# Convolution taps of a two-direction state-space layer: x taken from PSUM, all four taps of B and C on ScalarE

**Profile.** The page is one execution under the profiler, slowest core; times in us unless marked ns, Lnnn a source line. Parts: engine busy times, 40 slices in busy tenths (PEclk is TensorE's granted clock), DMA queues, the critical chain, the costliest instruction groups (busy, mean ns, idle before and its releaser), DMA issues.

```text
span 6399.8 us, 86358 instructions
## 1 busy us (share of the span) xinstructions
PE 5764.9 (90%) x29244; PEld 2475.8 (39%) x29244; DVE 5064.3 (79%) x10232; ACT 4078.0 (64%) x8996; POOL 3928.1 (61%) x2909
## 2 busy tenths in 40 slices
PE   6999987997999997899799999789979999978987
PEld 1222225664322222566432222256642222225664
DVE  7888827997788882799788888289968888828995
ACT  1888775664287877566428787656642878865654
POOL 1888873553198887355319888645531988864543
PEclk7999998997799999899779999889977999999997
DMA  2555540000155554000015555300002555530000
GB/s 56 108 113 113 109 98 15 1 1 1 42 116 113 113 111 88 15 1 1 1 47 119 113 112 112 79 15 1 1 1 54 115 111 115 112 75 2 1 1 14
DMA packets 80936, 386.58 MB, mean 60 GB/s; under 512 B 20328, under 2 KB 33520, under 8 KB 39024
## 3 DMA queue, kind: packets, MB, share of 16 engines
q0 software_dynamic: 46080, 335.56, 24.8%
q1 hardware_dynamic: 34416, 45.50, 2.7%
HBM read 10.86 MB, written 8.39 MB: 3 GB/s over the span
## 4 chain that ended last, share of the span: by engine, by line
PE 65%; DVE 21%; ACT 6%; DMA 3%; issue 2%; POOL 2%; SPq 0%; ACTq 0%; POOLq 0%; DVEq 0%
PE PS L545 14%; PE PS L572 13%; PE PS L522 12%; DVE SM L1253 5%; DVE AR L1356 5%; PE PS L774 3%; PE PS L647 2%; PE PS L680 2%; DMA XH<-AR 2%; DVE XT L1452 2%; PE PS L701 2%; PE PS L677 2%; PE PS L682 1%; ACT AR L905 1%; ACT AR L867 1%
## 5 line engine op out<-in xcount | busy, mean ns | idle before, releaser
L867 ACT ACTIVATE AR<-PS,SM 128x512 f32<-128x512 f32 x4096 | 2486.3, 689 | 826.3 <-PE PS L572 795.0
L1253 DVE TENSOR_REDUCE SM<-PS 128x1 f32<-128x512 f32 x4096 | 2529.1, 681 | 373.3 <-PE PS L522 372.2
L522 PE MATMUL PS<-KST,QST 96*128 96x512 f16 x3072 | 1295.9, 425 | 21.1 <-issue 17.8
L1071 POOL TENSOR_TENSOR AR<-AR 128x2048 f32<-128x2048 f32 x304 | 1181.2, 3886 | 60.9 <-ACT AR L867 36.8
L1071 POOL TENSOR_TENSOR XH<-XH,AR 128x2048 f32<-128x2048 f32 x304 | 1180.2, 3882 | 58.7 <-ACT AR L867 34.4
L572 PE MATMUL PS<-QST,KST 98*128 98x512 f16 x3072 | 1135.6, 384 | 69.6 <-ACT AR L867 68.8
L545 PE MATMUL PS<-AR,XT 128*32 128x512 f32 x8192 | 1092.7, 605 | 16.2 <-ACT SM L852 14.8
L1356 DVE SCALAR_TENSOR_TENSOR AR<-AR,ConvW 128x128 f32<-128x128 f32 x1536 | 659.0, 494 | 67.5 <-ACT AR L905 55.1
L572 PEld LDWEIGHTS PS<-QST,KST 98*128 98x128 f16 x3072 | 287.8, 97 | 1068.8 <-ACT AR L867 879.1
L1088 POOL TENSOR_SCALAR AR<-AR,ConvW 128x128 f32<-128x128 f32 x512 | 304.6, 607 | 520.2 <-ACT AR L903 520.1
L522 PEld LDWEIGHTS PS<-KST,QST 96*128 96x128 f16 x3072 | 303.6, 99 | 575.3 <-DVE SM L1253 376.0
(11 more groups left out here) (236 smaller groups left out, 8859.6 us busy)
## 6 DMA issues: line engine op xcount, KB each, us to landing
AR<-AR POOLq DMA_DIRECT2D x160, 1024.0 KB, 7.0
XH<-AR POOLq DMA_DIRECT2D x160, 1024.0 KB, 7.0
KST<-AR SPq DMA_DIRECT2D x96, 128.0 KB, 2.4
QST<-QS SPq DMA_DIRECT2D x288, 32.0 KB, 1.9
X<-x SPq DMA_DIRECT2D x16, 512.0 KB, 8.2
out<-AR SPq DMA_DIRECT2D x4, 2048.0 KB, 6.4
SM<-QS SPq DMA_DIRECT2D x96, 32.0 KB, 1.8
QST<-MR SPq DMA_DIRECT2D x48, 4.0 KB, 1.7
```

What stands on the lines that cost most here:

```text
L522: mm(PS[:, c % NM, :], QST[t % 3][0:QROWS, h, 128 * qs:128 * qs + 128], KST[0:QROWS, h, kg * 512:kg * 512 + 512], start=True, stop=True).t ...
L867: A(PR[:, (t * NK + kt) % SLOTS, h, :], PS[:, SCORES + (t * UNITS + u) % NS, :], ACT.Exp, scale=SC[:, 2:3]).then_inc(probs_ready, 1)
L1071: g_.tensor_tensor(ACCP[t % 2], ACCP[t % 2], probs, ALU.add).then_inc(pool_added, 1)
L1253: v.tensor_reduce(MX[t % 2][:, h * 4 + qs, kg:kg + 1], PS[:, PLACE["max", t, n] % NM, :], AX.X, ALU.max).then_inc(wide_done, 1)
```

**Old kernel.**

- time, median of 3 runs: 6395.22 us (6393.79 to 6404.27)
- the profiled execution's own time: 6401.78 us
- its span: 6399.8 us
- PE busy: 5764.9 us (90%)
- DVE busy: 5064.3 us (79%)
- ACT busy: 4078.0 us (64%)
- POOL busy: 3928.1 us (61%)
- stretch 1160 to 1560 us, mostly this layer: PE 326.33, DVE 358.72, ACT 224.15, POOL 176.21 of 400.00 us busy
- `taps` on DVE (L1356), whole span: 659.0 us in 1536 steps, mean 494 ns

**Task.**

```python
zxbcdt = x @ in_proj
z, xbc, dt = jnp.split(zxbcdt, [D_INNER, D_INNER + CONV_DIM], axis=-1)
xp = jnp.pad(xbc, ((0, 0), (K - 1, 0), (0, 0)))
conv = sum((xp[:, i:i + l, :] * conv_w[:, i] for i in range(K))) + conv_b
xbc = jax.nn.silu(conv)
xh, Bm, Cm = jnp.split(xbc, [D_INNER, D_INNER + D_STATE], axis=-1)
...
y = _ssd(xh, dt, A, Bm, Cm) + xh * D[None, None, :, None]
yg = y.reshape(b, l, D_INNER) * jax.nn.silu(z)
...
h_f = _mamba3(x, fwd_...)
h_b = _mamba3(x[:, ::-1, :], bwd_...)[:, ::-1, :]
return h_f + h_b
```

**Patch.** ScalarE no longer copies the bank to SBUF. It makes all four taps of B and C from PSUM, four instructions of 128 columns, and then the first tap of x, two instructions as before. GpSimd has only the two additions left. VectorE reads the other taps of x from PSUM instead of SBUF. TensorE issues `front_z` right after `front`, ahead of `log_decays` and `y_turn`, and `y_turn`, which writes into the bank, waits for the six steps of `taps`.

```diff
-        XB = [ar([3, 131]) for _ in range(2)]
...
-        F_PE, F_ACT, F_DVE = 2, 7, 10
+        F_PE, F_ACT, F_DVE = 2, 8, 10
...
-        BC_STEPS = 4
+        BC_STEPS = 2
...
                     pe.wait_ge(b_dve[d], n * B_DVE + 6)
                     if not last:
-                        pe.wait_ge(f_act[d], (n + 1) * F_ACT + 5)
+                        pe.wait_ge(f_dve[d], (n + 1) * F_DVE + 6)
...
                     ssd(n, d)
                     if left > d:
                         front(n + d + 1, ahead)
+                        front_z(n + d + 1, ahead)
                     if left > 0:
                         log_decays(n + 1, d)
                     y_turn(n, d, left == 0)
-                    if left > d:
-                        front_z(n + d + 1, ahead)
                     y_out(n, d)
...
                 def front(n, d):
                     act.wait_ge(f_pe[d], n * F_PE + 1)
                     act.wait_ge(f_dve[d], n * F_DVE)
-                    A(XB[d].rearrange("p f l -> p (f l)"), PS[:, 4 * d, 0:393], ACT.Copy).then_inc(f_act[d], 1)
+                    for k in range(4):
+                        o = 262 + (k if d == 0 else 3 - k)
+                        A(BP[d][:, k, :], PS[:, 4 * d, o:o + 128], ACT.Identity, scale=ConvW[:, d, 2, k:k + 1],
+                          bias=ConvB[:, d, 2:3] if k == 0 else 0.0).then_inc(f_act[d], 1)
                     o = 0 if d == 0 else 3
-                    A(BP[d][:, 3, :], PS[:, 4 * d, 262 + o:390 + o], ACT.Identity, scale=ConvW[:, d, 2, 0:1], bias=ConvB[:, d, 2:3]).then_inc(f_act[d], 1)
-                    A(BP[d][:, 2, :], PS[:, 4 * d, 265 - o:393 - o], ACT.Copy, scale=ConvW[:, d, 2, 3:4]).then_inc(f_act[d], 1)
                     for f in range(2):
                         A(U[d][:, f, :], PS[:, 4 * d, 131 * f + o:131 * f + o + 128], ACT.Identity,
                           scale=ConvW[:, d, f, 0:1], bias=ConvB[:, d, f:f + 1]).then_inc(f_act[d], 1)
...
                 def taps_bc(n, d):
-                    pool.wait_ge(f_act[d], n * F_ACT + 3)
-                    for k in range(2):
-                        o = k + 1 if d == 0 else 2 - k
-                        g_.tensor_scalar(BP[d][:, k, :], XB[d][:, 2, o:o + 128], ConvW[:, d, 2, k + 1:k + 2], None, ALU.mult).then_inc(bc_conv[d], 1)
-                    pool.wait_ge(bc_conv[d], n * BC_STEPS + 2)
+                    pool.wait_ge(f_act[d], n * F_ACT + 4)
                     two = lambda k: BP[d][:, k:k + 2, :].rearrange("p k l -> p (k l)")
                     g_.tensor_tensor(two(0), two(0), two(2), ALU.add).then_inc(bc_conv[d], 1)
-                    pool.wait_ge(bc_conv[d], n * BC_STEPS + 3)
+                    pool.wait_ge(bc_conv[d], n * BC_STEPS + 1)
                     g_.tensor_tensor(U[d][:, 2, :], BP[d][:, 0, :], BP[d][:, 1, :], ALU.add).then_inc(bc_conv[d], 1)
...
                 def taps(S, n, d):
 
-                    dve.wait_ge(f_act[d], n * F_ACT + 5)
+                    dve.wait_ge(f_act[d], n * F_ACT + 6)
                     for k in range(1, 4):
                         o = k if d == 0 else 3 - k
                         for f in range(2):
                             if k > 1:
                                 S.settle(S.n - 1)
-                            S.did(v.scalar_tensor_tensor(out=U[d][:, f, :], in0=XB[d][:, f, o:o + 128], scalar=ConvW[:, d, f, k:k + 1], in1=U[d][:, f, :],
+                            S.did(v.scalar_tensor_tensor(out=U[d][:, f, :], in0=PS[:, 4 * d, 131 * f + o:131 * f + o + 128], scalar=ConvW[:, d, f, k:k + 1], in1=U[d][:, f, :],
                                                          op0=ALU.mult, op1=ALU.add))
```

More of the change, by code:

```diff
@@ L1355, in taps @@
                                 S.settle(S.n - 1)
-                            S.did(v.scalar_tensor_tensor(out=U[d][:, f, :], in0=XB[d][:, f, o:o + 128], scalar=ConvW[:, d, f, k:k + 1], in1=U[d][:, f, :],
+                            S.did(v.scalar_tensor_tensor(out=U[d][:, f, :], in0=PS[:, 4 * d, 131 * f + o:131 * f + o + 128], scalar=ConvW[:, d, f, k:k + 1], in1=U[d][:, f, :],
                                                          op0=ALU.mult, op1=ALU.add))
                 def silus(S, n, d):
-                    dve.wait_ge(f_act[d], n * F_ACT + 7)
+                    dve.wait_ge(f_act[d], n * F_ACT + 8)
                     S.did(v.scalar_tensor_tensor(out=V3[d][n % 2], in0=TH[d][:, 0:2, :], scalar=1.0, in1=U[d][:, 0:2, :], op0=ALU.add, op1=ALU.mult))
@@ L1368, in silu_z @@
                     dve.wait_ge(b_dve[d], (n - 1) * B_DVE + 6)
-                    dve.wait_ge(f_act[d], n * F_ACT + 6)
+                    dve.wait_ge(f_act[d], n * F_ACT + 7)
                     S.did(v.scalar_tensor_tensor(out=SZ[d], in0=TZ[d], scalar=1.0, in1=PS[:, 4 * d + 1, 0:DI], op0=ALU.add, op1=ALU.mult))
```

**Estimate beforehand.** The prediction took each half (7.13 us) to be bound by ScalarE's front, the copy of y and TensorE's work behind it; about 0.28 us more in some 252 halves gave +70 us, so 6465 us, between 6390 and 6515 us.

**After the run.** The kernel now needs 2.2% more time.

The changed kernel takes 6540.98 us (6539.19 to 6541.94, 4 runs) where the kernel before took 6395.61 us in the same comparison: a ratio of 1.0224, with a 95% interval of 1.0207 to 1.0242. It is slower by 145 us, twice the forecast of 70 us and beyond the end of the range (6515 us).

A forecast was written before the change was run, and what follows sets the result against it.

The forecast's parts named there:

- the forecast of 70 us: Whole kernel: about 0.28 us more in each of some 252 halves; slower by over 0.2% with chance 0.73.
- The loop through ScalarE: State-space half: 1.71 us to the copy of y, 0.43 to the output matmul, 4.99 to the next front; not relieved.
- VectorE's gain would turn into waiting: VectorE's taps: some 1.0 us saved a half becomes waiting, as ScalarE and TensorE come 0.1 to 0.4 us later.
- The term of ScalarE's front: ScalarE's front: wide copy goes, four taps of B and C replace two; 0.99 us becomes 1.10 to 1.40 us.
- the 0.2% below which the prediction spoke of no change: Whole kernel: a time within 0.2% of the kernel before, given a chance of 0.08.
- The z projection, the step that failed: TensorE's queue: moving it forward fills a gap but uncovers the wait for the copy of y; gives nothing.
- The taps of x from PSUM: VectorE's taps: PSUM operands and less GpSimd work bring a step nearer 0.26 than 0.43 us, some 1.0 us a half.

**Why the prediction had the direction right and the size wrong.**

**The main cause.** The changed kernel is 145 us slower, and about 121 us of that is TensorE's clock. The change left TensorE a gap of 0.96 us in each half, ahead of the output matmul, where before the z projection had been at work while ScalarE copied y. With such gaps the granted clock, which before had stayed at 1.00 between the first and the last halves of an image, falls again and again: 44 of 252 halves each have a stretch at TensorE's lower level of 1.2 GHz (0.53 of full speed over 6.3 us of one) and take 10.0 to 10.25 us instead of 7.25. With the z projection alone put back in its old place the clock stayed at 1.00 and the kernel took 6419.87 us instead of 6540.98; with the z projection left in its new place and a useless copy of it put into the gap, it took 6398.48 us. More work for TensorE made the kernel 143 us faster. The Trainium skill, in "TensorE: Matmul & The Clock Gate", section "A second HAM failure mode: psum-queue depth-cycling", tells of a kernel in which short but frequent idle times between groups of matmuls let the clock swing between its two levels; the trace here agrees, with stretches at 1.00 and one at 0.53.

**The loop through ScalarE, right.** The prediction said that a half is one loop: ScalarE's instructions of the front, the copy of y behind them in the same queue, the output matmul that it releases, and TensorE without a gap until the next front; and that VectorE's gain would turn into waiting. It did. The half at full clock is 1.80 + 0.46 + 4.99 = 7.25 us, the taps on VectorE shrank from 2.58 to 1.65 us, and the wait ahead of them grew from 0.19 to 0.84 us. With B and C made as before and only x read from PSUM the same sum gave 1.45 + 0.46 + 4.99 = 6.90 us, and 6330.12 us in all, 1.2% faster than before, as ScalarE then copies 131 columns (0.18 us) and not 393 (0.39 us): ScalarE's queue ahead of the copy of y set the pace in either direction.

**The term of ScalarE's front, too large.** The prediction had 0.1 to 0.4 us a half and took 0.28. The wide copy and two taps of B and C had taken 0.99 us from start to start; the four taps take 1.11 us, as the three without a bias of their own take 0.25 us and not 0.35. The half grew by 0.09 us, 23 us in all. The kernel with the z projection put back shows nearly this term alone: 6419.87 us beside 6403.32 us for the kernel before, 17 us more, a ratio of 1.0019. That is at the edge of the 0.2% below which the prediction spoke of no change (the interval is 1.0008 to 1.0031). So the direction follows from the right mechanism, but that the slowdown came out clear is luck: the cost that made it clear is one that the prediction did not have.

**The z projection, the step that failed.** The prediction said that moving it forward fills one gap of TensorE, uncovers the wait for the copy of y, and gives nothing. It weighed the gap as time on the chain, where the move is indeed free: moved alone in the kernel before, it left the median half at 7.16 us. But it did not ask what idle time does to the clock. Moved alone it cost 41 us (6444.06 beside 6403.32, 0.6%), of which 11 halves with a stretch at the lower clock account for 31 us; on top of the longer front it cost about 121 us. The forecast of 70 us was three times the 23 us of the front, and half of the whole with this term in it.

**The taps of x from PSUM, right.** A step was expected to come nearer to 0.26 us than 0.43; six take 1.65 us, about 0.27 each. What made them slow before shows in the spread of their lengths: first the kernel before, then the changed one (count, then the shortest, median and longest step in ns).

```profile
L1356 DVE SCALAR_TENSOR_TENSOR AR<-AR,ConvW x1536: 334/453/877, 1003.2 to 6225.0; 128x128 f32<-128x128 f32 x192
L1351 DVE SCALAR_TENSOR_TENSOR AR<-PS,ConvW,AR x1536: 340/343/353, 997.8 to 6364.9; 128x128 f32<-128x128 f32 x192
```

Before, the steps with no GpSimd instruction beside them took 0.34 us (0.26 from start to start), although both inputs lay in SBUF; in a typical half of that trace the two slow steps, 0.87 and 0.62 us, lay beside GpSimd's two additions. By the Trainium skill ("SBUF — State Buffer", section "Who interferes with whom") a VectorE instruction with two inputs in SBUF contends with GpSimd instructions that read SBUF, and one with a single SBUF input, outside VectorE's 2-port modes, does not. The trace agrees: in the kernel with B and C made as before, where GpSimd makes two taps and both additions beside the steps, the taps from PSUM took 1.64 us. So PSUM is not faster by itself here; it takes the taps out of GpSimd's way, and GpSimd's smaller load was not needed for that.

**What stays open.** Which pattern of idle time lets the clock fall is not settled. One gap of 0.96 us in a half of 7.25 us did; with the z projection put back a gap of 0.68 us in a half of 7.25 us did not, nor did one of 0.61 us in a half of 6.90 us, when only x came from PSUM, nor the one of 0.63 us in the kernel before; with the z projection moved alone, two gaps of 0.22 and 0.47 us in a half of 7.16 us did, rarely. Neither the longest gap nor the sum puts these in one order: with the z projection put back TensorE stands still for 0.68 us and once more for about 0.11 us in a half, and the clock held; with the two gaps, 0.69 us together, it fell at times.

**What to carry to other kernels.**

Follow the queue of the in-order engine that stands between two works of the bottleneck engine: here each 0.1 us of ScalarE ahead of the copy of y is 25 us in 252 halves, and 0.9 us off the taps on VectorE brought nothing while ScalarE's front stayed as long. Work that hides TensorE's wait for another engine also holds its clock; before it is moved, look at the gaps that it leaves, and afterwards at the granted clock by stretches and not only at the mean of the run, which moved just from 0.922 to 0.902. When a change of several parts loses, take parts of it back one at a time: here x from PSUM and the moved z projection, with B and C left to GpSimd as before, gain 1.2%.

**What the runs showed of the hardware that I had not expected.**

One gap of 0.96 us in each half of 7.25 us was enough for the granted clock to fall in 44 of 252 halves, and a useless matmul of 0.60 us in the gap kept it at 1.00. A tap on VectorE with both inputs in SBUF took 0.34 us alone and up to 0.87 us beside GpSimd's additions; with one input in PSUM it took 0.34 us either way. An instruction of 128 columns on ScalarE reading PSUM took 0.35 us from start to start with scale and bias from SBUF tensors and 0.25 us with the scale alone; a plain copy took 0.39 us for 393 columns and 0.18 us for 131.
